# Four 1 MB key-block loads issued from ScalarE's queue instead of SyncE's

**Trace summary.** The page is one execution under the profiler, slowest core; times in us unless marked ns, Lnnn a source line. Parts: engine busy times, 40 slices in busy tenths (PEclk is TensorE's granted clock), DMA queues, the critical chain, the costliest instruction groups (busy, mean ns, idle before and its releaser), DMA issues.

```text
span 438.7 us, 5600 instructions; the slowest of 8 cores (429.3 to 438.7 us)
## 1 busy us (share of the span) xinstructions
PE 412.5 (94%) x1968; PEld 192.9 (44%) x1968; DVE 235.4 (54%) x518; ACT 159.7 (36%) x308; POOL 98.2 (22%) x103
## 2 busy tenths in 40 slices
PE   4999999997999999599999999999999999999990
PEld 1544444443444444244444444544444444444450
DVE  3699999887686525433513341443443316545322
ACT  5665549344550241203412151443315031435010
POOL 0002443553242105021050421113020202101110
PEclk9999999998999999979999999999999999999996
DMA  8999974899594697926463454355275443746401
GB/s 216 305 328 328 328 284 84 202 285 269 134 202 109 142 192 133 180 45 148 114 151 72 103 137 97 82 121 134 48 137 128 97 98 94 107 87 121 96 3 52
DMA packets 84643, 65.72 MB, mean 150 GB/s; under 512 B 70016, under 2 KB 70016, under 8 KB 82432
## 3 DMA queue, kind: packets, MB, share of 16 engines
q1 hardware_dynamic: 81408, 54.81, 51.9%
q0 software_dynamic: 3200, 10.49, 9.8%
HBM read 45.36 MB, written 3.15 MB: 111 GB/s over the span
## 4 chain that ended last, share of the span: by engine, by line
PE 68%; DVE 14%; DMA 7%; issue 5%; ACT 2%; SPq 1%; POOL 1%; DVEq 0%; POOLq 0%; ACTq 0%
PE O L699 31%; PE S L676 11%; PE B L676 10%; PE T L676 10%; DMA spare<-adj_own 4%; DVE cidx L1064 3%; DVE rows L1097 2%; DVE cand L1059 2%; DMA x_rows<-x_n_blocks 2%; PE A L738 2%; PE S L784 1%; DVE x_cols L1038 1%; DVE p_rows L1117 1%; ACT x_rows L862 1%; DVE x_rows L1111 1%
## 5 line engine op out<-in xcount | busy, mean ns | idle before, releaser
L699 PE MATMUL O<-x_rows,spare 128*128 128x512 f16 x516 | 118.2, 379 | 0.0
L676 PE MATMUL S<-x_cols,y 128*128 128x512 f16 x384 | 87.5, 379 | 1.3 <-DVE y L1148 0.7
L676 PE MATMUL T<-x_cols,y 128*128 128x512 f16 x384 | 88.1, 381 | 0.0
L1117 DVE TENSOR_TENSOR p_rows<-rows,p_rows 128x512 f16<-128x512 f32 x64 | 49.0, 767 | 53.9 <-ACT p_rows L862 53.5
L699 PEld LDWEIGHTS O<-x_rows,spare 128*128 128x128 f16 x516 | 50.5, 98 | 60.0
L699 PE MATMUL O<-x_rows,p_third 128*128 128x512 f16 x252 | 57.8, 379 | 0.0
L676 PEld LDWEIGHTS S<-x_cols,y 128*128 128x128 f16 x384 | 37.4, 98 | 46.1 <-DVE y L1148 1.2
L676 PEld LDWEIGHTS T<-x_cols,y 128*128 128x128 f16 x384 | 37.8, 99 | 43.9 <-issue 1.9
L606 POOL DMA_INDIRECT rows<-adj,pick x32 | 32.8, 1024 | 71.7 <-DVE p_rows L1117 66.5
L888 ACT ACTIVATE rows<-rows,nbias 128x512 f32<-128x512 f32 x64 | 45.6, 713 | 3.5 <-DVE nbias L1105 3.5
L862 ACT ACTIVATE p_rows<-rows 128x512 f16<-128x512 f32 x64 | 39.6, 620 | 11.0 <-DMA spare<-p_rows 5.9
(11 more groups left out here) (154 smaller groups left out, 342.1 us busy)
## 6 DMA issues: line engine op xcount, KB each, us to landing
rows<-adj_own SPq DMA_DIRECT2D x32, 256.0 KB, 11.7
x_rows<-x_n_blocks SPq DMA_DIRECT2D x7, 1024.0 KB, 18.2
x_rows<-x_t_blocks SPq DMA_DIRECT2D x4, 1024.0 KB, 21.8
spare<-x_t_blocks SPq DMA_DIRECT2D x2, 1024.0 KB, 16.3
wv<-x_t_blocks SPq DMA_DIRECT2D x2, 1024.0 KB, 18.2
spare<-adj_own SPq DMA_DIRECT2D x8, 256.0 KB, 4.8
x_rows<-wq SPq DMA_DIRECT2D x4, 256.0 KB, 5.2
x_rows<-wk SPq DMA_DIRECT2D x4, 256.0 KB, 5.9
```

The lines of the kernel that those rows point to most:

```text
L676: mm = pe.matmul(psum, sta(a, k), mov(b, k), start=(k + a + b == 0), stop=(k == KC - 1 and a == 1))
L699: mm = pe.matmul(O[n % 2][:, :], pT[k % NP][:, a, j, :], xn[:, g * JB + j, b, :], start=(g + j + a + b == 0), stop=(g == G - 1 and j == JB ...
L1117: dve.tensor_tensor(pr[:, k % NP, 1], rows[:, n % 2, g * KB:(g + 1) * KB], pr[:, k % NP, 0], ALU.subtract).then_inc(p_lo, 1)
```

**Old kernel.**

| what | value |
|---|---|
| median of three runs | 439.23 us |
| the profiled execution's own time | 440.49 us |
| span of its slowest core, shown in the profile | 438.7 us |
| TensorE busy in that span | 412.5 us (94%) |
| VectorE, ScalarE, GpSimd busy | 235.4, 159.7, 98.2 us |
| loads of row-wise blocks from SyncE | 1 MB each, 18.2 us in the median from issue to landing |

**Reference program.**

```python
def _L0(x, adj, Wq, bq, Wk, bk, Wv, bv):
    q = x @ Wq.T + bq; k = x @ Wk.T + bk; v = x @ Wv.T + bv
    a = q @ k.T / sqrt(512) + adj + adj
    return softmax(a) @ v
def _L1(X, A, W, b, a_self, a_neigh):          # graph attention, 8 heads of 64
    feats = einsum('nf,hfd->hnd', X, W)
    dense = leaky(e_self[:, :, None] + e_neigh[:, None, :]) + NEG_INF * (1 - A)
    return relu(softmax(dense) @ feats + b)
x = layernorm(x + _L0(x, adj, ...))            # x, adj: (4096, 512), (4096, 4096) fp32
x = layernorm(x + _L1(x, adj, ...))
```

**Modification.** In the first tile the loads of blocks 4 to 7 leave SyncE's program and are issued by ScalarE on its own hardware queue, each behind ScalarE's conversion of block g + 2. The conditions on the memory are the same, except that block 7 needs only the column-wise splits in either version, and that ScalarE now does the waiting. Sizes, destinations and the semaphores that the loads raise stay as they are.

```diff
--- before.py
+++ after.py
@@ -432,10 +432,8 @@
             def load_x(g):
                 if g == 0:
                     sp.wait_ge(c_ready, 1)
-                elif g in (3, G - 1):
-                    keys_split(sp, NXT if g == 3 else G)
-                elif g > 3:
-                    rows_split(sp, g - 2)
+                elif g == 3:
+                    keys_split(sp, NXT)
                 sp.dma_start(xn_stage[g], x_n_blocks[g].rearrange("p (j d) -> p j d", j=JB)
                              ).then_inc(xn_in[g % KC], 16)
 
@@ -467,8 +465,6 @@
                             load_adj(n + 2, g)
                         if n * G + g + NP - 1 < e * G:
                             turn_exp(n * G + g + NP - 1)
-                        if n == 0 and g < KC:
-                            load_x(KC + g)
                         if (n, g) == (0, 4):
                             load_small()
                         if g == 0 and n + 3 < e and not winner(n + 3) and n + 3 != LAST:
@@ -879,6 +875,15 @@
                     rows_split(act, g)
                 scaled(xn[:, JB * g:JB * (g + 1), 0, :], xn_stage[g], 1.0).then_inc(xn_hi, 1)
 
+            def load_x(g):
+
+                if g < G - 1:
+                    rows_split(act, g - 2)
+                else:
+                    keys_split(act, G)
+                act.dma_start(xn_stage[g], x_n_blocks[g].rearrange("p (j d) -> p j d", j=JB)
+                              ).then_inc(xn_in[g % KC], 16)
+
             def exponent(n, g):
 
                 act.wait_ge(nb_set, n + 1)
@@ -976,6 +981,8 @@
                             small(step)
                         if n == 0 and g + 2 < G:
                             xn_high(g + 2)
+                        if n == 0 and g < KC:
+                            load_x(KC + g)
                         if b == 0 and weight_chunk(n, g) is not None:
                             weight(weight_chunk(n, g))
 
```

**Forecast.** The prediction took TensorE's wait for VectorE's rowT as the bound. A certain 0.4 us plus about 1.5 from fewer overlaps gave near 2 us off 439: 437.2 us, range 432 to 441.5.

**Effect.** Change in run time: +2.2%.

The change made the kernel slower: 448.86 us (median of four runs, 444.85 to 449.53) against 438.34 us (four runs of before, 436.98 to 440.38). The ratio is 1.0217, with a 95% interval of 1.0142 to 1.0292. The forecast was 437.2 us, 432 to 441.5.

A forecast was written before the change was run, and what follows sets the result against it.

The forecast's parts named there:

- block 4 comes earlier and ScalarE waits less: First tile: block 4's load starts at 75.05 us, not 77.98; ScalarE's 6.96 us wait for it falls by about 2.9.
- SyncE's 0.52: Cost of each of ScalarE's four load issues, about 0.52 us, falling in time it would have waited for block 4.
- blocks 5 and 6 follow likewise: First tile, loads behind block 4: they too come earlier, as block 4 does by about 2.9 us.
- the sum: Total gain: 0.4 us certain plus about 1.5 from fewer overlaps of VectorE with GpSimd, near 2 us of 439.
- The wait for rowT: TensorE's wait at 98.7 us, set by VectorE, which gains 0.4 us certainly and perhaps 2 more.
- its wait of 2.87 us for rowT: TensorE at 98.7 us; only small waits follow, so what this wait loses or wins reaches the end.
- The other side: ScalarE stands at splits, delaying exponentials and VectorE's low parts; TensorE waits 4 us more, 443 us; slower by over 1%: 0.12.

**Why the prediction was wrong.**

**The main cause.** Transposing transfers from SyncE's queue and 1 MB loads from ScalarE's queue, in flight at the same time, make each other slow, and TensorE has to wait for the transposes. With the change, transposes on the slowest core took 11.4 to 25.8 us from issue to landing and the loads 7.4 to 20.9; before, on a core with complete records, 3.4 to 10.3 and 7.8 to 10.8. TensorE waited 14.8 us for transposes that it had never waited for. Two runs show that it takes both, the second queue and the transposes. With the loads just as early but in the one queue of the transposes, the kernel took 1.0008 of the time of before instead of 1.0217. With the loads in the second queue as in the change, but five transposes replaced by plain copies of the same size, it took 0.9866. A third run agrees: with two queues that take turns, each transpose on the slowest core landed in 3.0 to 3.1 us, though the taking of turns itself cost time (1.0153).

**SyncE is held up as well.** The 25.8 us include 9.68 us in which SyncE did nothing but issue that one transpose. The usual time is 1.2 us, and the longest before, in the same part of the first tile, was 5.55 (core 4). What stands behind it in SyncE's program leaves later.

**The size.** The slowest core of after, core 5, has a span of 446.8 us and had 433.6 before, 13.2 more. TensorE's waits explain 11.6 of it: 14.8 for the transposes, less 4.5 for rowT, which went away, plus 1.3 in three small waits that grew. Matmuls at the lower clock behind pauses explain another 1.3: after, two groups of twelve took 4.45 and 4.08 us, where 2.75 is usual (3.0 more), before two took 4.07 and 3.18 (1.8 more). The last 0.3 us is not assigned.

**Right: block 4 comes earlier and ScalarE waits less.** The forecast was an issue 2.9 us earlier; it became 2.9 on core 0 (78.48 to 75.58 us) and 2.0 on core 5 (78.01 to 76.02). ScalarE's wait for block 4 on core 5 fell from 6.26 us to 2.07, and its conversion began 1.7 us earlier; the rest of the shorter wait is ScalarE reaching it later. Each issue cost ScalarE 0.33 to 0.38 us, where the forecast took SyncE's 0.52.

**Wrong: "blocks 5 and 6 follow likewise".** This is the step that failed: the blocks behind block 4 were to come earlier just as block 4 does. They did leave earlier, by 1.4 to 2.0 us on core 5, but they landed later. Block 5 took 13.5 us to land, and ScalarE converted it 2.7 us later than before (93.23 instead of 90.56); the last of the four took 20.9 us. With this step failed the sum, which had no term for the transfers that stay in SyncE's queue. It put what the change of queue does to landing times at nothing, without a reason. A transpose of up to 10.3 us had cost TensorE nothing before; those of up to 25.8 cost it 14.8 us.

**The wait for rowT went, but not for the forecast's reason.** VectorE was to finish rowT, which TensorE waits for, 0.4 to about 2 us earlier. On core 5 it began it 6.9 us later (107.54 instead of 100.60). TensorE did not wait for it only because it came there itself at 118.4, after a transpose. On seven of the eight cores rowT began at 102.4 to 107.5 us; before it was 99.8 to 102.5. Core 0 alone did as forecast: rowT 2.0 us earlier, span 428.9 instead of 432.2; one core of one execution proves little. With the loads as early but in SyncE's queue, rowT began at 98.9 to 100.4 us on all cores of the profiled execution. So an early load can feed VectorE sooner, but the time stayed at 1.0008 (0.9965 to 1.0051), where a gain of 2 us would be 0.995.

**A reading that was off.** The forecast said that behind its wait of 2.87 us for rowT, at 98.7 us, TensorE has only small ones. The profile before shows a second wait for rowT on the same core, of 4.6 us, at 182 to 186 us. It did not decide the outcome.

**The other side was named with the wrong mechanism.** The way to a slower time was said to be ScalarE standing at its waits with exponentials behind it, at 443 us. With those waits and small loads alone the ratio was 1.0060 (1.0013 to 1.0106), about 2.6 us, and TensorE waited for no transpose on the slowest core.

**Issuing from a second engine.** The Trainium skill, "DMA: Bandwidth & Descriptors", section "Issuing engines are not separate DMA queues", says that issuing from several engines at once saves only the issuing time, as the transfers share the same engines. The traces agree that no load landed faster: on core 5 the fastest took 7.4 us after and 7.2 before. The Trainium skill says on the same page, section "Rules for kernel authors", in a row on transposes that corrupt each other's data, that a transpose next to ordinary transfers needs nothing. That rule is about correct data; for time, the runs here show 3.0 us alone and up to 25.8 beside loads of another queue.

**What stays open.** Why the two kinds of transfer slow each other was not tried inside the transfer engines. Nor was it separated whether the transposing does it or its small packets: before, core 0 had 6720 packets under 512 bytes from 74 to 112 us, with plain copies for five transposes 2084. Plain copies in one queue were not run, so a small cost of the second queue by itself could hide in their gain. What lets a core escape is open too: with the last two loads alone moved, core 3 waited 11.6 us for one transpose and core 6 for none, in the same execution. With the first two loads alone moved, one core waited 7.6 us, yet the time was that of before (0.9995); with the last two alone it was 1.0169. That these are worse is measured, why is not.

**What to carry to other kernels.**

Before a load is moved to a second queue, look at what runs in the first at that time: if it holds transposing transfers that the critical engine will wait for, cost their landing as well as the load's. Here, keeping both in one queue was worth 2%. In a kernel on many cores, a collision that strikes some cores in an execution and not others sets the time, since the slowest core counts: a fast core 0 in a profile says little.

**What the hardware showed that was not expected.**

The transfer engines can be booked as busy and move little: with the last two loads on the second queue, 1.10 of their time for 74 GB/s over 12 us, against 0.97 for 182 GB/s in the same stretch with one queue. By an estimate from share and count, a packet of SyncE's queue took 0.24 us there (0.828 of 12 us on 16 engines for 672 packets) and 0.07 with one queue (0.964 for 2610). A share of busy time near one says nothing of the bandwidth by itself; read it beside the GB/s.
